# Written-out pair-count build and row gathers, transformer batches of 64 steps, and half of the source one-hots on GpSimd

## The diff under test

The loops of the build and of the gathers are written out, with constant addresses; the gathers take their indices straight from the index table, without the staging copy. In the build GpSimd makes the source one-hots of the odd steps (8 of the 32 a span). The transformer's batches have 64 steps in place of 128, 13 in place of 7, so that `LAG` is 25; the scores and weights lie in a ring of 256 steps. In the last rounds the products of odd groups go to a second place in PSUM, free by then, the matmuls wait for the adds of the group before last, and VectorE weighs a group before it adds the one before.

```diff
-        def spans(eng, body):
-            with eng.Fori(0, bk.SPANS // 2) as i:
-                for b in range(2):
-                    body(i, b, 2 * i + b)
+        def spans(body):
+            for n in range(bk.SPANS):
+                body(n // 2, n % 2, n)
...
                     for e in range(SPAN):
-                        col = bass.ds(n * SPAN + e, 1)
-                        dve.tensor_scalar(OHS[:, b, e, :], iota[:, :], local[:, 1, col], None, ALU.is_equal)
+                        col = slice(n * SPAN + e, n * SPAN + e + 1)
+                        if e % 2 == 0:
+                            dve.tensor_scalar(OHS[:, b, e, :], iota[:, :], local[:, 1, col], None, ALU.is_equal)
...
+            @block.gpsimd
+            def _(pool):
+                def odd_src_onehots(i, b, n):
+                    pool.wait_ge(counted.sem, counted.after(n + 1))
+                    for e in range(1, SPAN, 2):
+                        col = slice(n * SPAN + e, n * SPAN + e + 1)
+                        ins = pool.tensor_scalar(OHS[:, b, e, :], iota[:, :], local[:, 1, col], None, ALU.is_equal)
+                        if e % GS == GS - 1:
+                            ins.then_inc(odd_ready.sem, 1)
...
-                    pe.load(regs, table[0:1, bass.ds(n * WORDS, SPAN + 1)])
+                    pe.load(regs, table[0:1, n * WORDS:n * WORDS + SPAN + 1])
...
+                            pe.wait_ge(odd_ready.sem, odd_ready.after(quarters))
...
+def gather_rows(net, pool, taken, slots, indices, table, gathered, spilled):
+    for n in range(1, net.GROUPS + 1):
+        g = (n - 1) % NG
+        pool.wait_ge(*taken(n))
...
+            pool.indirect_dma_start(out=slots[:, g, e, :], out_offset=None, in_=table,
+                                    in_offset=bass.IndirectOffsetOnAxis(ap=indices[:, k:k + 1], axis=0)
+                                    ).then_inc(gathered[g].sem, 16)
...
+BATCH = 64
...
-    LAG = P // GS + 9
+    LAG = BATCH // GS + 9
+    KEPT = 4 * BATCH
...
+        def spread(m):
+
+            return m + LAG > G and m % 2
+
+        def products_of(m, e):
+            if spread(m):
+                return pQX[:, e, 0:width]
+            return pA[:, e // 2, (e % 2) * 256:(e % 2) * 256 + width]
...
+                    if ours(n - LAG):
+                        weigh(n - LAG)
                     if ours(n - LAG - 1):
                         add(n - LAG - 1)
-                    if ours(n - LAG):
-                        weigh(n - LAG)
...
-                    if m > 1:
-                        pe.wait_ge(added.sem, added.after(GS * (m - 1)))
+                    if spread(m):
+                        pe.wait_ge(taken.sem, taken.after(G + NG))
+                    free = m - 2 if m + LAG - 1 > G else m - 1
+                    if free > 0:
+                        pe.wait_ge(added.sem, added.after(GS * free))
```

More of the change, by code:

```diff
@@ L135, in gather_sems @@
         self.loops += 1
-        self.staged = self.loop_sem("indices_staged")
         return [self.loop_sem(f"gathered{g}") for g in range(NG)]
@@ L869, in pair_counts @@
         onehot_ready, counted, evicted = (net.loop_sem(n) for n in ("onehot_ready", "counted", "evicted"))
+        odd_ready = net.loop_sem("odd_src_onehot_ready")
         kept = [net.loop_sem(f"kept{b}") for b in range(2)]
@@ L903, in onehots @@
                             ins.then_inc(onehot_ready.sem, 1)
-                spans(dve, onehots)
+                spans(onehots)
+            @block.gpsimd
[7 more added lines that the diff above has]
+                            ins.then_inc(odd_ready.sem, 1)
+                spans(odd_src_onehots)
             @block.tensor
@@ L921, in count @@
                         if e % GS == 0:
-                            pe.wait_ge(onehot_ready.sem, onehot_ready.after(n * (SPAN // GS) + (e // GS + 1)))
+                            quarters = n * (SPAN // GS) + (e // GS + 1)
+                            pe.wait_ge(onehot_ready.sem, onehot_ready.after(quarters))
+                            pe.wait_ge(odd_ready.sem, odd_ready.after(quarters))
                         pe.matmul(pC[:, b, bass.ds(place[e], 1), :], OHS[:, b, e, :], OHD[:, b, e, :], start=False,
@@ L927, in count @@
                               stop=True, skip_group_check=True).then_inc(counted.sem, 1)
-                spans(pe, count)
+                spans(count)
             @block.scalar
@@ L940, in evict @@
                     ins.then_inc(evicted.sem, 1)
-                spans(act, evict)
+                spans(evict)
             @block.sync
@@ L948, in _, with keep @@
                     sp.sem_inc(kept[b].sem, 16)
-                for n in range(bk.SPANS):
-                    i, b = divmod(n, 2)
+                def keep(i, b, n):
                     at = n * WORDS + SPAN + 1
@@ L958, in _ @@
                                  AS[:, b, 0:SPAN, :]).then_inc(kept[b].sem, 16)
+                spans(keep)
                 for b in range(2):
@@ L1014, in edge_fields @@
         inr = net.sb(sc, "row_in", [P, RG, P])
-        flag = net.flag_rows[:, :, 0:P]
-        hole = net.hole_rows
+        flag = net.sb(sc, "row_flag", [P, RG, P])
+        hole = net.sb(sc, "row_hole", [P, RG, P])
         ri = net.sb(sc, "row_i", [P, RG, P], I32)
@@ L1025, in _ @@
                     link(dve.memset(b[:, S:net.SP], 0))
-                link(dve.memset(net.flag_rows[:, :, P], 0.0))
                 src, dloc = F["src"], F["dloc"]
@@ L1086, in _ @@
                 sp.wait_ge(net.stored.sem, net.stored.after(32))
[L1087 to L1091, removed]
+                per_batch = BATCH * P
+                sp.dma_start(net.flag_rows[:, :, :], bass.AP(tensor=net.lin.tensor, offset=0, ap=[
+                    [P, BATCH], [per_batch, net.NB], [1, P + 1]])).then_inc(net.loaded.sem, 16)
+                sp.dma_start(net.hole_rows[:, :, :], net.lin[1, 0:net.NB * per_batch].rearrange(
+                    "(b p q) -> p b q", p=BATCH, q=P)).then_inc(net.loaded.sem, 16)
                 sp.dma_start(net.hole[:, :], net.lin[1, 0:net.V].rearrange("(p q) -> p q", p=P)
@@ L1340, in rule_terms @@
     net.pe_done.passed(3)
[L1345 to L1379, removed]
+def gather_rows(net, pool, taken, slots, indices, table, gathered, spilled):
+    for n in range(1, net.GROUPS + 1):
+        g = (n - 1) % NG
+        pool.wait_ge(*taken(n))
+        pool.sem_inc(net.pool_turn, 1)
+        pool.wait_ge(spilled.sem, spilled.after(n))
+        pool.sem_inc(net.pool_turn, 1)
+        for e in range(GS):
+            k = (n - 1) * GS + e
+            pool.indirect_dma_start(out=slots[:, g, e, :], out_offset=None, in_=table,
+                                    in_offset=bass.IndirectOffsetOnAxis(ap=indices[:, k:k + 1], axis=0)
+                                    ).then_inc(gathered[g].sem, 16)
 def groups_in(net, i):
@@ L1454, in relation_scores @@
         half = net.sb(sc, "ident_ones_half", [P, P + 1], BF16)
-        net.index_stage = net.sb(sc, "index_stage", [P, 2, IT], I32)
         so.place(sc)
@@ L1606, in __init__ @@
         self.k = k
-        self.first, self.last = k * P // GS + 1, min(net.GROUPS, (k + 1) * P // GS)
-        self.step, self.rows = k * P, (self.last - self.first + 1) * GS
+        self.first, self.last = k * BATCH // GS + 1, min(net.GROUPS, (k + 1) * BATCH // GS)
+        self.step, self.rows = k * BATCH, (self.last - self.first + 1) * GS
 def run_flags(net):
-    nc, RG, H = net.nc, net.RG, net.HEADS
+    nc, NB, H = net.nc, net.NB, net.HEADS
+    BANK = 512 // BATCH
     with ExitStack() as sc:
-        edge = net.sb(sc, "run_flags", [P, 2, RG])
-        wide_edge = net.sb(sc, "run_flags_wide", [P, 2, RG, H])
+        edge = net.sb(sc, "run_flags", [BATCH, 2, NB])
+        wide_edge = net.sb(sc, "run_flags_wide", [BATCH, 2, NB, H])
         pt = [net.ps(sc, f"run_flags_turned{k}", [P, 2, 512]) for k in range(2)]
@@ L1627, in _ @@
                     link(dve.tensor_copy(net.row_flags[:, k, 0:512], pt[k][0:H, 0, :]))
-                    link(dve.tensor_copy(net.row_flags[:, k, 512:RG * P], pt[k][0:H, 1, 0:RG * P - 512]))
+                    link(dve.tensor_copy(net.row_flags[:, k, 512:NB * BATCH],
+                                         pt[k][0:H, 1, 0:NB * BATCH - 512]))
             @block.tensor
@@ L1633, in _ @@
                 for k in range(2):
-                    for g in range(RG):
-                        ins = pe.transpose(pt[k][0:H, g // 4, (g % 4) * P:(g % 4 + 1) * P], wide_edge[:, k, g, :],
-                                           net.ident[:, :])
+                    for g in range(NB):
+                        at = g % BANK * BATCH
+                        ins = pe.transpose(pt[k][0:H, g // BANK, at:at + BATCH], wide_edge[:, k, g, :],
+                                           net.ident[0:BATCH, 0:BATCH])
                 ins.then_inc(net.pe_done.sem, 1)
@@ L1652, in conv_pass @@
     G = net.GROUPS
-    batches = [Batch(net, k) for k in range(net.RG)]
-    LAG = P // GS + 9
```

(54 more changed lines are left out.)

## The program it belongs to

```python
# layers 2 and 3: sums over edges of rows taken at src, added at dst
h = jax.ops.segment_sum(xs[s], d, num_segments=N)
...
msgs = embeddings[row] * norm[:, None]
out = jax.ops.segment_sum(msgs, col, num_segments=num_nodes)
...
# layer 4, twice: attention over the edges of each target node
k_j = k[src] + e
alpha = jnp.einsum('ehc,ehc->eh', q[tgt], k_j) / jnp.sqrt(jnp.float32(C))
amax = jax.ops.segment_max(alpha, tgt, num_segments=n)
ex = jnp.exp(alpha - amax[tgt])
denom = jax.ops.segment_sum(ex, tgt, num_segments=n)
a = ex / denom[tgt]
msg = (v[src] + e) * a[..., None]
out = jax.ops.segment_sum(msg, tgt, num_segments=n).reshape(n, HID)
```

## The kernel as it stood

| what | value |
|---|---|
| time, median of three runs | 6048.31 us (6044.45 to 6048.82) |
| profiled execution, its own time | 6069.5 us |
| profiled execution, span of the trace | 6067.7 us |
| busy: TensorE / VectorE / ScalarE / GpSimd | 57% / 65% / 34% / 41% |
| build, first to last source one-hot | 2258.5 to 2911.3 us |
| build, start to start of neighbouring one-hots on VectorE | 0.16 us, 32 a span |
| gathers of the two transformer layers, per gather | 995 ns, and 0.30 us before the next |
| first transformer layer, gathers | 3371.20 us to shortly after 4420 us |
| its last rounds (weigh and sum only) | about 4425 to 4590 us |
| one such round: TensorE matmuls | 2.18 us |
| one such round: ScalarE one-hots and copy | 1.28, 0.72 and 0.20 us |
| one such round: VectorE weigh, then four adds | 0.69 us, then 0.29 to 0.30 us each |
| granted TensorE clock in those rounds | 0.50 |

### Its profile

How to read it: one execution, slowest core, us unless ns; L and a number is a source line. 1 busy time by engine, 2 the same in 40 slices (tenths; PEclk the granted TensorE clock), 3 DMA queues, 4 the chain that set the end, 5 groups by cost and what they waited for, 6 DMA issues and landing times. The chain is left out here.

```text
span 6067.7 us, 86224 instructions
## 1 busy us (share of the span) xinstructions
PE 3441.7 (57%) x19727; PEld 2855.6 (47%) x19772; DVE 3921.2 (65%) x11404; ACT 2056.1 (34%) x4961; POOL 2505.6 (41%) x2621
## 2 busy tenths in 40 slices
PE   1764555555515834444767456666653456766652
PEld 1331555555504623333766356665643355666642
DVE  5871777777557776777123457777756457777755
ACT  0554444444400002222000025554551025554551
POOL 0001777777700000000000577777710677777710
PEclk9886666566657976666888557777755557777755
DMA  3665555555513623333653466666630466666630
GB/s 93 248 269 208 147 146 149 147 147 147 154 52 109 187 76 138 139 143 140 248 195 145 136 176 200 201 201 201 200 92 19 136 175 201 200 200 200 197 95 27
DMA packets 606932, 953.38 MB, mean 157 GB/s; under 512 B 66962, under 2 KB 402626, under 8 KB 588948
## 3 DMA queue, kind: packets, MB, share of 16 engines
q1 hardware_dynamic: 483820, 625.21, 30.8%
q0 software_dynamic: 117744, 321.81, 19.0%
q10 hardware_dynamic: 5048, 2.49, 0.2%
HBM read 575.92 MB, written 373.33 MB: 156 GB/s over the span
## 5 line engine op out<-in xcount | busy, mean ns | idle before, releaser
L1369 POOL DMA_INDIRECT k_rows<-kv_conv,index_stage x1616 | 1607.3, 995 | 479.5 <-issue 417.7
L1915 PE MATMUL pA<-summands,onehot_sum 128*128 128x136 f32 x3232 | 716.0, 387 | 446.2 <-DVE summands L1815 444.7
L1903 PE MATMUL pQX<-QX,onehotT 128*128 x3232 | 705.1, 385 | 412.8 <-DVE weight_terms L1771 352.1
L1369 POOL DMA_INDIRECT k_rows<-fused_table,index_stage x808 | 822.8, 1018 | 239.9 <-issue 195.1
L1915 PEld LDWEIGHTS pA<-summands,onehot_sum 128*128 128x128 f32 x3232 | 610.5, 274 | 530.1 <-DVE summands L1815 529.5
L1903 PEld LDWEIGHTS pQX<-QX,onehotT 128*128 128x128 f32 x3232 | 616.2, 281 | 483.5 <-issue 482.3
L1353 POOL COPY index_stage<-src_i 128x16 int32 (+1 forms) x102 | 25.4, 249 | 1962.0 <-POOLq L1708 1961.6
L1966 ACT ACTIVATE away<-iota,dloc 128x128 f32<-128x128 f32 x1616 | 516.0, 390 | 722.7 <-PE pA L1915 720.0
L1550 PE MATMUL pQX<-QX,onehotT 128*128 x1616 | 454.9, 453 | 463.1 <-DVE rule_scores L1515 448.5
L1770 DVE TENSOR_TENSOR products<-k_rows,pQX 128x512 f32<-128x512 f32 x404 | 276.5, 684 | 518.1 <-DMA k_rows<-kv_conv,index_stage 514.0
L1550 PEld LDWEIGHTS pQX<-QX,onehotT 128*128 128x128 f32 x1616 | 379.3, 293 | 486.1 <-issue 486.1
(11 more groups left out here) (475 smaller groups left out, 6512.2 us busy)
## 6 DMA issues: line engine op xcount, KB each, us to landing
second_halves<-k_rows SPq DMA_DIRECT2D x606, 256.0 KB, 3.1
v_rows_back<-second_halves SPq DMA_DIRECT2D x404, 256.0 KB
fused_table<-fused_rows SPq DMA_DIRECT2D x200, 512.0 KB, 5.2
pair_matrices<-counts SPq DMA_DIRECT2D x88, 1024.0 KB, 3.9
pair_counts<-pair_matrices SPq DMA_DIRECT2D x50, 1600.0 KB, 6.3
rows<-second_halves SPq DMA_DIRECT2D x202, 256.0 KB, 2.8
k_rows<-kv_conv,index_stage POOLq DMA_INDIRECT x1616
k_rows<-fused_table,index_stage POOLq DMA_INDIRECT x808
```

The costliest lines, as they stand in the source:

```text
L1369: pool.indirect_dma_start(out=slots[:, g, e, :], out_offset=None, in_=table, in_offset=bass.IndirectOffsetOnAxis(ap=stage[:, place, k:k + ...
L1903: ins = pe.matmul(pQX[:, e, 0:D + H], OT[:, (n - 1) % 2, e, :], net.QX[:, bass.ds(t, 1), 0:D + H], start=True, stop=True)
L1915: ins = pe.matmul(pA[:, e // 2, (e % 2) * 256:(e % 2) * 256 + width], OS[:, b, e, :], M[:, b, e, :], start=True, stop=True)
```

## Expected

TensorE's 4.83 us chain was to pace the build, gathers the layers, ScalarE or TensorE the last rounds: 6048 - 220 - 200 - 10 + 20 = 5638, rounded up to 5645 us, 8 times in 10 between 5580 and 5740.

## Timing with the edit

The edit saved 3.4% of the run time.

The kernel after takes 5838.72 us (median of four runs, 5834.84 to 5841.44); the kernel before, beside it, 6047.75 us. The ratio is 0.9655, with a 95% interval of 0.9638 to 0.9672: faster by 209 us, about half of the 403 us forecast, and outside the range. The profiled execution of after has a span of 5839.6 us, that of before 6067.7 us, so the two traces differ by 228 us.

What follows compares the result with a forecast made beforehand.

Steps and rivals of the forecast that it cites:

- The last rounds: Layers' ends: overlap and fewer rounds turn 161 us into 60 us, twice, a gain of 200 us.
- The gathers: Transformer layers: instruction and 0.30 us gap stay; dropped staging wait gains some 10 us, six more batches a layer cost 20 us.
- The build: 88 spans: writing out TensorE's loop removes 6.19 us idle, every span goes at 4.9 us, 430 us, gaining about 220 us.
- the turn of TensorE's loop: Build: assumed cause of TensorE's 6.19 us idle time, across which ScalarE's copies begin 9.96 us apart.
- A second term of that step: Build: 8 one-hots a span on GpSimd, priced by a 289 ns cast, cost it some 2.4 us, hidden.
- VectorE's bound of 5.2 us a span: Build: VectorE's 32 one-hots at 0.16 us would bound a span at 5.2 us; 24 take 3.9 us.

## Looking back

### Why the prediction was wrong

The main cause of the measured outcome: the kernel is 209 us faster because the transformer layers end sooner. After the last gather of a layer, rounds remain that only weigh and sum; there were 41 a layer at 3.93 us and are now 25 at some 2.15 us, and this stretch fell from 175.5 to 72.0 us in the first layer and from 175.4 to 72.9 us in the second, together 206 us of the 228 us by which the traces differ. It was shown part by part: with the overlap of TensorE and VectorE in these rounds undone the stretch took 112 us a layer (kernel 5913.5 us, ratio 0.9763 to before), and with batches of 128 steps and the overlap kept 107 us (5903.3 us, ratio 0.9745).

**The last rounds: right, with some luck in the sum.** The forecast of 200 us met 206 us. The step said that TensorE and VectorE would overlap once the products have a second place, and that ScalarE's 2.2 us or TensorE's 2.18 us would bound a round at about 2.4 us. It came to about 2.15 us. TensorE's granted clock rose in these rounds (0.75 and 0.77 against 0.52 and 0.50, most rounds' eight matmul records 1.17 us in place of 2.18 us), but that is not what set the pace: rounds whose matmuls still took 2.15 us began 2.08 and 2.39 us apart. ScalarE, whose one-hots and copy are some 2.2 us a round, was busy for 9.84 and 9.87 us of two stretches of 10 us; that it is the limit is read from the trace, and no run changed its work alone. The luck: the step counted rounds alone, and the stretch after the last gather holds some 14 us more than 41 rounds before and 18 us more than 25 rounds after, which the cheaper rounds paid for.

**The gathers: right in sum, the loss not explained.** The step said that written-out gathers keep their instruction and their 0.30 us gap, and that six more batches a layer cost a little beside them: 10 us gained and 20 us lost. The gathers took 1058.5 and 1058.2 us after 1051.8 and 1057.9 us, 7 us more in all: their instructions took 1624.9 us in place of 1607.3 us (1006 ns each in place of 995), and the time between them fell by some 11 us. That the batches made the instructions longer is not shown. With batches of 128 steps and all else as in the kernel after, the gathers took 1051.2 and 1054.5 us, but with batches of 64 steps and only the overlap undone they took 1052.8 and 1053.6 us, just as little.

**The build: wrong, and this is the step that failed.** The prediction took TensorE's 6.19 us of idle time in every second span to be "the turn of TensorE's loop", to be gone when the loop was written out: 220 us. The build gave 19 us (665.0 to 645.9 us). The loop has gone, and the idle time has not: TensorE's idle time of 6 to 7 us in every second span stands in the written-out kernel too. It is the load of 17 registers from the span table. A row of that table is 72 bytes. On even spans the load begins on a multiple of 16 bytes (counted from the table's start) and took 1.35 to 1.38 us, on odd spans 8 bytes off one and took 4.3 to 7.4 us. Two more words a row put all loads on such a multiple: the build of the kernel after fell to 467.1 us and the kernel to 5668.4 us (ratio 0.9358). The same two words in the kernel before, with its loops and all one-hots on VectorE, gave a build of 473.8 us and 5875.5 us (ratio 0.9696). And with the table put 8 bytes later in the padded kernel, all 88 loads took 4.03 us or more and the build 652.3 us.

**A second term of that step was mis-sized and hidden by the first.** GpSimd's one-hot was put at the 289 ns of a cast, 2.4 us for 8; it took 675 ns, 5.4 us for 8. In the kernel after that cost nothing, as GpSimd waited for TensorE anyway. With all loads on a multiple of 16 bytes GpSimd was busy for 380.00 of 380 us of the build: it had become the limit, at 5.3 us a span (467.1 / 88) where the forecast had 4.9 us. VectorE's bound of 5.2 us a span for all 32 one-hots was about right: the looped build with the padded table ran at 5.4 us a span (473.8 / 88), with VectorE busy for 373.62 of 380 us. So moving one-hots to GpSimd changed the limit, and together with the written-out loop it won 7 us; no run moved fewer of them.

The trace before could have told. The loads are instructions of the sequencer, not counted as busy, so the idle time ends on "issue"; but asked for its line, the trace before lists them, 1352 ns at the least, 3240 in the median and 6968 at the most. It also lists TensorE's branch, of which there is one for each turn of the loop, that is, for each two spans (duration ns min/median/max, first and last start us; L889 is the loop, L913 the load):

```profile
L889 PEldq COMPARE_BRANCH  x1: 215/215/215, 2303.6 to 2303.6; - x1
L913 PEldq TENSOR_LOAD <-span_table_row x1: 1360/1360/1360, 2304.0 to 2304.0; - x1
...
L913 PEldq TENSOR_LOAD <-span_table_row x1: 6513/6513/6513, 2308.7 to 2308.7; - x1
...
L889 PEldq COMPARE_BRANCH  x1: 215/215/215, 2318.6 to 2318.6; - x1
```

The branch at 2303.6 us is followed by a short load, and ScalarE's next copy comes 4.83 us after the one before. The long load, from 2308.7 to 2315.2 us, lies between the two branches, in the middle of the loop's body, and TensorE's matmuls start behind it at 2315.68 us. So the prediction had the rows the wrong way round: it put the interval of 9.96 us between ScalarE's copies across the loop's turn, but that interval lies inside a pair of spans, and the turn is in the short one.

On the price of such loads, the Trainium skill's page "Runtime: NRT & Kernel Launch", section "Instruction fetch mechanics", has about 200 ns a register even in bulk; the page speaks of loads from HBM, and the table here lies in SBUF. The loads 8 bytes off come near it (4.03 us / 17 = 0.24 us a register); those on a multiple of 16 bytes are far below (1.36 us / 17 = 0.08 us), and the measurement decides. The same section of the Trainium skill warns that a taken branch can stall an engine until instructions are fetched, where the target lies outside the pages at hand. The idle time here was no such stall: TensorE's branch took 215 ns, and the written-out kernel has the idle time too.

What stays open is what stretches a load beyond 1.36 or 4.03 us. One-hots are not the reason, since loads beside both engines' one-hots ahead of the first store took 4.04 us. The packet records point at the 1 MB stores: with every load 8 bytes off a multiple of 16 bytes, the 60 loads with no store packet in flight took 4.03 to 4.04 us and the 22 with one to four in flight on average 4.26 to 4.75 us; in the kernel after with padded rows, the two loads with none in flight took 1.36 and 1.38 us and the 25 with more than twelve 2.2 to 2.8 us. That fits in every trace, but no run took the stores away.

### What to carry to other kernels

An idle time that ends on "issue" is no proof of a loop's or a branch's cost: list the sequencer's own instructions around it, with their shortest and longest, and see on which side of the branch the time lies, before giving it a name. Where an engine loads registers from a table in a steady cycle, look at the byte at which each load begins; here two words of padding a row were worth 180 us, almost as much as the whole change. A pattern that repeats with a loop's turns may belong to the data's layout, which the loop only happens to match. And work moved to another engine is priced by that engine's time for the same operation: GpSimd's 675 ns a one-hot did no harm while TensorE waited for its loads, and set the pace once it did not.

Where a layer ends in rounds that hand over between two engines, a second place for what they pass and fewer such rounds each paid about two thirds of what both paid together (68 and 64 of 103 us), so the two are not added.

### What the runs showed of the hardware that was not expected

- A register load of 17 words on TensorE took 1.36 us when it began on a multiple of 16 bytes from the start of its table in SBUF, 4.03 us when it began 8 bytes off one, and more when packets of the 1 MB stores were in flight, up to 2.8 and 7.4 us.
- A 128x128 bf16 one-hot (compare with a column) took GpSimd 675 ns on average. From start to start it was 685 ns in the median while VectorE made its one-hots and 577 ns once VectorE had stopped (86 pairs). VectorE's one-hots came 0.16 us apart alone; beside GpSimd three quarters of them still did, and most of the others came 0.19 to 0.20 us apart.
- In the transformer's last rounds the granted TensorE clock was 0.50 to 0.52 (close to the level of 1.2 GHz all through) while TensorE worked 2.18 us of each 3.93 us, and 0.75 to 0.77 (both levels, 1.2 and 2.4 GHz) with a round every 2.15 us. The round's pace did not follow the clock: eight matmuls took 2.15 us at 0.50 and 1.17 us later, and rounds began 2.1 to 2.4 us apart at either.
